# Routing of a mixture of experts: another order for the last tiles' gates, ranks and slot numbers

### What does this kernel compute?

```python
x = x + gnn(layernorm(x), W_fc, attn_l, attn_r, W_res, src, dst)   # relu(res + agg), 768 wide
xt = layernorm(x)
scores = softmax(xt @ gate_w.T)                  # 1250 x 32
topk_w, topk_idx = top_k(scores, 2)
topk_w = topk_w / (topk_w.sum(-1) + 1e-20)
h = gelu(xt @ W1[e] + b1[e]); h = gelu(h @ W2[e] + b2[e])
z = h @ W3[e] + b3[e]; out_e = z @ Wl[e] + bl[e]
x = x + sum over the two chosen e of topk_w * out_e
```

### Which lines change?

The first tile's reciprocal is computed apart from the other nine, and GpSimd's first scaling waits for it alone. ScalarE executes a square root whose result is not read ahead of the first tile's deviation. On TensorE the gates of the eighth tile (index 7) move ahead of the ninth tile's turn; the tenth tile's turn moves ahead of the ninth tile's gates; the tenth tile's gates run as four chunks, then the third trio's ranks, then two chunks; the slots of the first two trios move behind these. VectorE's copy of the turned tenth tile moves ahead of the ninth tile's search. GpSimd makes three of the third trio's six one-hots. The two parts of a number are accumulated in the same 32 columns by separate products, and VectorE's copy and sum are gone.

```diff
                 g.tensor_tensor(ex[:, lo:hi, :], lg[:, lo:hi, :], mx8[:, lo:hi, 0:1].broadcast_to([P, hi - lo, NX]),
                                 ALU.subtract).then_inc(ex_lg, 1)
 
-            def one_hots(n):
+            def one_hots(n, ks):
 
                 pool.wait_ge(rank_summed, n + 1)
                 for t in range(*TRIOS[n]):
-                    for k in range(2):
+                    for k in ks:
                         g.tensor_scalar(sla[:, t, k, :], iota_p[:, :], rank[:, t, k:k + 1], None, ALU.is_equal)\
                             .then_inc(sl_ready, 1)
 
             pool.wait_ge(rden_ready, 1)
-            for t in range(NT):
+            scale(0)
+            pool.wait_ge(rden_ready, 2)
+            for t in range(1, NT):
                 scale(t)
             for i in range(2, WSLOTS):
                 g.memset(xg[i], 0.0).then_inc(xg_zeroed, 1)
             for n in range(2):
                 numbers(n)
-                one_hots(n)
+                one_hots(n, range(2))
             numbers(2)
+            one_hots(2, range(1, 2))
 
 
             for i in range(2):
...
                 dve.wait_ge(wide_step, WEND)
             dve.sem_inc(attention_done, 1)
             link(v.tensor_scalar(rden[:, :, :], agg4[:, :, :, D], 1e-37, None, ALU.max))
-            v.reciprocal(rden[:, :, :], rden[:, :, :]).then_inc(rden_ready, 1)
+            v.reciprocal(rden[:, 0, :], rden[:, 0, :]).then_inc(rden_ready, 1)
+            v.reciprocal(rden[:, 1:NT, :], rden[:, 1:NT, :]).then_inc(rden_ready, 1)
 
 
             def x1_sum(t):
...
 
                 dve.wait_ge(rank_summed, n + 1)
                 for t in range(*TRIOS[n]):
-                    for k in range(2):
+                    for k in range(2 if n == 3 else 1):
                         v.tensor_scalar(sla[:, t, k, :], iota_p[:, :], rank[:, t, k:k + 1], None, ALU.is_equal)\
                             .then_inc(sl_last, 1)
 
...
             z9 = NT - 1
             norm2(z9)
             largest(NT - 3)
-            largest(NT - 2)
-            choices(2)
             dve.wait_ge(h2_turned, NT)
             v.tensor_copy(xgT[z9 % 2][:, 3:6, :], duo[:, 1, 0:3 * P].rearrange("p (c n) -> p c n", c=3))\
                 .then_inc(h2T_ready, 1)
+            largest(NT - 2)
+            choices(2)
             positions(2)
             one_hots(2)
             largest(z9)
...
             one_hots(3)
             link(v.tensor_copy(n_all[:, :], banks[5][:, NT * NX:(NT + 1) * NX]))
             dve.wait_ge(slots_done, 1)
-            link(v.tensor_copy(slot_f[:, :], banks[0][:, 0:NX]))
-            link(v.tensor_tensor(slot_f[:, :], slot_f[:, :], banks[0][:, NX:2 * NX], ALU.add))
-            link(v.tensor_scalar(slot_s[:, :], slot_f[:, :], 4096.0, None, ALU.add))
+            link(v.tensor_scalar(slot_s[:, :], banks[0][:, 0:NX], 4096.0, None, ALU.add))
             v.tensor_single_scalar(slot_g[:, :], slot_s[:, :], 1, ALU.logical_shift_right).then_inc(slots_ready, 1)
 
             dve.wait_ge(ex_ready, 1)
...
                 a.activation(sd2[:, t % 2:t % 2 + 1], sq[:, t % 2:t % 2 + 1], ACT.Sqrt, bias=eps[:, 0:1],
                              scale=1.0 / F).then_inc(sd2_ready, 1)
 
+            a.activation(unread2[:, :], eps[:, :], ACT.Sqrt)
             deviation2(0)
 
             def logits(t):
...
             for t in range(NT):
                 if t + 1 < NT:
                     deviation2(t + 1)
-                else:
-                    logits(t - 1)
                 act.wait_ge(h2_turned, t + 1)
                 for i in range(2 if t < NT - 1 else 1):
                     a.activation(xgT[t % 2][:, 3 * i:3 * i + 3, :],
                                  duo[:, i, 0:3 * P].rearrange("p (c n) -> p c n", c=3), ACT.Copy)\
                         .then_inc(h2T_ready, 1)
-                if 1 <= t < NT - 1:
+                if t:
                     logits(t - 1)
             logits(NT - 1)
             act.wait_ge(ex_lg, 3)
...
                     if n < 2:
                         pe.wait_ge(sl_ready, 2 * t + 2)
                     elif n == 2:
-                        pe.wait_ge(sl_last, 2 * (t - TRIOS[2][0]) + 2)
+                        pe.wait_ge(sl_last, 3)
+                        pe.wait_ge(sl_ready, 15)
                     else:
-                        pe.wait_ge(sl_last, 9)
+                        pe.wait_ge(sl_last, 6)
                     for k in range(2):
-                        ins = T.matmul(banks[0][:, 0:2 * NX], sla[:, t, k, :],
-                                       slb[:, t, k].rearrange("p i n -> p (i n)"),
-                                       start=(t + k == 0), stop=(t == NT - 1 and k == 1))
+                        for i in range(2):
+                            ins = T.matmul(banks[0][:, 0:NX], sla[:, t, k, :], slb[:, t, k, i, :],
+                                           start=(t + k + i == 0), stop=(t == NT - 1 and k + i == 2))
                 if n == 3:
                     ins.then_inc(slots_done, 1)
 
-            def gates(t):
-
-                pe.wait_ge(h2T_ready, t * 2 + 2)
-                if t:
-                    pe.wait_ge(logits_read, t)
-                for c in range(C6):
+            def gates(t, cs=range(C6)):
+
+                if cs[0] == 0:
+                    pe.wait_ge(h2T_ready, t * 2 + 2)
+                    if t:
+                        pe.wait_ge(logits_read, t)
+                for c in cs:
                     ins = T.matmul(banks[4][:, NX * (t % 2):NX * (t % 2 + 1)], xgT[t % 2][:, c, :], gateT[:, c, :],
                                    start=(c == 0), stop=(c == C6 - 1))
-                ins.then_inc(logits_done, 1)
+                if cs[-1] == C6 - 1:
+                    ins.then_inc(logits_done, 1)
 
             residual(0)
             residual(1)
...
                     residual(t + 2)
                 if t in (5, 8):
                     ranks(t // 3 - 1)
+                if t == NT - 2:
+                    gates(t - 1)
                 turn2(t)
-                if t:
+                if 1 <= t < NT - 2:
                     gates(t - 1)
+            turn2(NT - 1)
             gates(NT - 2)
-            turn2(NT - 1)
             pe.wait_ge(summed, 2 * NT)
+            gates(NT - 1, range(0, 4))
+            ranks(2)
+            gates(NT - 1, range(4, C6))
             slots(0)
             slots(1)
-            ranks(2)
-            gates(NT - 1)
+            ranks(3)
             slots(2)
-            ranks(3)
             slots(3)
 
             def bias(t, i):
```

More of the change, by code:

```diff
@@ L223, in gnn_moe_kernel @@
         sd2 = sb("sd2", [P, 2])
+        unread2 = sb("unread2", [P, 1])
         iota_p = sb("iota_p", [P, P], F16)
@@ L285, in gnn_moe_kernel @@
         slot_v = sb("slot_v", [P, 2, NX])
-        slot_f = sb("slot_f", [P, NX])
         wkp = sb("wkp", [P, NT * 2, 3], BF16)
```

### Where does the old version spend its time?

One profiled execution on the slowest core, in us unless ns is written; L12 is line 12 of the kernel. 1 busy time (PEld: TensorE's weight loads), 2 busy tenths in 40 slices (PEclk: granted clock), 3 DMA queues, 4 the chain that ended last, 5 costly groups with the idle time before them and its releaser, 6 DMA issues.

```text
span 638.1 us, 9914 instructions
## 1 busy us (share of the span) xinstructions
PE 567.7 (89%) x3125; PEld 425.0 (67%) x3125; DVE 377.7 (59%) x814; ACT 227.9 (36%) x593; POOL 285.2 (45%) x368
## 2 busy tenths in 40 slices
PE   4865799999999999969885999999999999999790
PEld 4753455555555555548874888888888888888440
DVE  6967799699988999978955222222222222222287
ACT  2771336644444444224522333333333333333100
POOL 2407777777776777057335133333333333331100
PEclk9985899999999999986955999999999999999955
DMA  7978988999888898232274499999998999994099
GB/s 246 316 313 253 311 288 306 391 369 307 311 312 279 314 313 307 72 133 98 95 254 130 142 319 351 334 329 312 329 329 317 328 332 325 321 336 150 37 364 359
DMA packets 58968, 175.97 MB, mean 276 GB/s; under 512 B 10303, under 2 KB 27095, under 8 KB 58419
## 3 DMA queue, kind: packets, MB, share of 16 engines
q1 hardware_dynamic: 40291, 96.43, 43.3%
q0 software_dynamic: 17680, 79.05, 35.0%
q10 hardware_dynamic: 960, 0.04, 0.1%
HBM read 160.84 MB, written 24.45 MB: 290 GB/s over the span
## 4 chain that ended last, share of the span: by engine, by line
PE 72%; DVE 11%; DMA 5%; issue 5%; POOL 4%; ACT 1%; SPq 1%; DVEq 0%; POOLq 0%
PE bank L1514 27%; PE bank L1695 14%; PE bank L1662 14%; PE bank L1669 9%; PE duo L1421 5%; POOL ring L549 4%; DMA ring<-edge_rows,si 2%; DVE xs L1202 2%; PE bank L1616 2%; DVE ring L971 1%; DVE aggw L950 1%; DVE bns L673 1%; PE bank L1467 1%; DVE xs L1090 1%; DMA edge_rows<-ring 1%
## 5 line engine op out<-in xcount | busy, mean ns | idle before, releaser
L1514 PE MATMUL bank<-ring,ohr 128*128 128x390 f32 x628 | 211.5, 499 | 7.0 <-DVE ring L814 7.0
L549 POOL DMA_INDIRECT ring<-edge_rows,si x157 | 159.2, 1014 | 73.4 <-PE bank L1514 28.3
L1514 PEld LDWEIGHTS bank<-ring,ohr 128*128 128x128 f32 x628 | 120.4, 193 | 93.5 <-issue 11.0
L814 DVE TENSOR_TENSOR ring<-ring,duo 128x780 f32<-128x780 f32 x157 | 147.0, 957 | 0.3 <-ACT duo L1279 0.3
L614 POOL DMA_INDIRECT y<-ring,so x32 | 32.6, 1019 | 158.1 <-DVE ring L1111 150.5
L1104 DVE TENSOR_SCALAR ring<-bank,bT 128x128 f32<-128x128 f32 x64 | 22.4, 351 | 109.1 <-PE bank L1669 106.0
L1421 PE MATMUL duo<-ident,ring 128*128 128x128 f32 x312 | 47.9, 294 | 26.1 <-DVE ring L686 11.6
L1111 DVE TENSOR_SCALAR ring<-bank,slot_v 128x384 f32<-128x384 f32 x32 | 19.8, 618 | 74.7 <-PE bank L1695 74.7
L1421 PEld LDWEIGHTS duo<-ident,ring 128*128 128x128 f32 x312 | 38.6, 152 | 29.2 <-DVE ring L971 10.2
L1268 ACT ACTIVATE ohr<-iota_p,ndm 128x128 f32<-128x128 f16 x157 | 49.6, 387 | 1.8 <-DVE flags L780 1.8
L1662 PE MATMUL bank<-ring,aggw 128*128 128x128 f32 x384 | 47.0, 281 | 0.0
(11 more groups left out here) (222 smaller groups left out, 757.1 us busy)
## 6 DMA issues: line engine op xcount, KB each, us to landing
aggw<-in_L_ffn_W SPq DMA_DIRECT2D x16, 768.0 KB, 4.7
aggw<-in_L_ffn_Wl SPq DMA_DIRECT2D x16, 768.0 KB, 9.7
aggw<-in_L_ffn_W SPq DMA_DIRECT2D x32, 256.0 KB, 6.4
ring<-y SPq DMA_DIRECT2D x9, 768.0 KB, 6.3
ring<-in_L_ffn_W SPq DMA_DIRECT2D x8, 768.0 KB, 4.7
ring<-in_L_ffn_Wl SPq DMA_DIRECT2D x8, 768.0 KB, 9.7
hres<-in_L_ffn_W SPq DMA_DIRECT2D x8, 768.0 KB, 4.7
hres<-in_L_ffn_Wl SPq DMA_DIRECT2D x8, 768.0 KB, 10.0
```

Source lines behind the costliest of these rows:

```text
L549: g.indirect_dma_start(ring[:, j % SLOTS * FX:(j % SLOTS + 1) * FX], None, h_dram, bass.IndirectOffsetOnAxis(si[:, j:j + 1], 0), bounds_ch ...
L814: v.tensor_tensor(G[:, k, :, 1:DX], G[:, k, :, 1:DX], w.unsqueeze(2).broadcast_to([P, H, D1]), ALU.mult).then_inc(mult_done, 1)
L1514: ins = T.matmul(pair(g, i), ohr[:, j % SLOTS, :], G[:, j % SLOTS, i * HH:(i + 1) * HH, 1:DX], start=(j == GROUPS[g]), stop=(j == GROUPS[g ...
```

### What were the times without the change?

| what | value |
|---|---|
| median of 3 runs (lowest, highest) | 637.99 us (637.17, 638.01) |
| the profiled execution | 639.87 us, its span 638.1 us |
| end of the attention stage (rden, in the chain) | 277.2 us |
| slots' list complete on VectorE (end of L1051) | 338.4 us |
| first gather issued; landed | 339.4 us; 343.2 us |
| TensorE, 277 to 283 us | 5.86 of 6.00 us busy, granted clock 0.72 |
| TensorE, 299 to 319 us | granted clock 1.00 |
| TensorE, 321 to 323 us | 0.85 of 2.00 us busy, granted clock 0.74 |
| TensorE, 323 to 337 us | granted clock 0.50 |

### Faster or slower?

The kernel now needs 0.78% less time.

The kernel after took 633.26 us (median of 4 runs, 632.88 to 634.30) against 638.00 us before: a ratio of 0.9922, 95% interval 0.9901 to 0.9943. In a second comparison it took 634.81 us (7 runs) against 637.52 us, a ratio of 0.9956 (0.9933 to 0.9980). The profiled execution took 634.30 us, its span 632.5 us.

A forecast was written before the change was run, and what follows sets the result against it. Between attention's end and the experts' first gather no engine is full; a serial chain through four engines bounds the time. Savings of 1.3 + 1.7 + 0.3 = 3.3 us from 638.0 us; predicted 634.4 us, range 631.8 to 636.6.

The forecast's parts named there:

- the experts only move forward: Behind the changed stretch: the experts are bound by TensorE and start earlier, with no gain of their own counted.
- Splitting the reciprocal saves 0.7 us ahead of the first sum: Ahead of GpSimd's first scaling: the 0.92 us reciprocal becomes an estimated 0.2 us for the first tile, some 0.7 us saved.
- Moving the table load saves another 0.6 us, together 1.3 us: Stretch's start: ScalarE's 1.28 us load moves into idle time, sparing VectorE's 0.62 us wait; with the split reciprocal 1.3 us.
- the first part: Start of the chain after attention: split reciprocal and moved table load together take off 1.3 us.
- The new order brings the search 1.7 us earlier: Last tile: its gates start near 329.1 us, so VectorE's search of their logits starts near 332.7 us, 1.7 us earlier.
- The shorter number saves 0.3 us: Slot's number at the end: two VectorE steps of 0.2 us each go, narrow products return 0.15 us; about 0.3 us.
- the narrow products were to give back 0.15 us: Slot's number on TensorE: twice as many narrow products cost 0.15 us of what the dropped VectorE steps save.
- A little more if TensorE keeps its clock near 321 us: Near 321 us: TensorE, less idle, may keep full clock longer; a possible extra gain given no size.
- The rival, half clock earlier and two residuals waited for, 638.0 us: New order halves TensorE's clock earlier, VectorE waits for two residuals, gain lost: 638.0 us; chance of the same time 0.1.

The follow-up runs named there:

- the tail's changes alone: Kernel after with the one reciprocal of all tiles back and no early square root, new order and shorter steps kept: 635.89 us against 637.99 us before, ratio 0.9967.

### Why the prediction held, and which step of it failed

The prediction was 634.4 us in a range of 631.8 to 636.6. Two comparisons gave 633.26 and 634.81 us, against 638.0 and 637.5 us before. The chain from the end of attention to the experts' first turn, 66.0 us in both traces before, was 62.1 and 62.0 us in both traces after.

**The main cause** is that TensorE does its share of this chain at half clock (1.2 GHz), and the change takes that slow work out of the way or ends it sooner. With the old order kept and TensorE's gaps filled with products that nobody reads, the kernel took 633.43 us against 637.52 us unfilled, as much as with the change, and the chain up to the list of slots took 57.15 us against 57.16 us in the changed kernel. With the gaps of the changed kernel filled as well, the total was the same (633.55 us). In the traces the change then still shortened the chain up to the list by 1.65 us. So of the 3.9 us that the change brings up to the list (61.07 to 57.16 us), about 2.3 us went with the slow clock. This split is rough: the filled changed kernel was at half clock in 321 to 323 us, where the filled kernel before still had full clock.

The change also shortened what lies behind the chain. From the experts' first turn to their second one it took 7.16 and 7.02 us before and 6.10 and 6.16 us after, with the full clock back sooner (before, 0.50 still in 347 to 349 us; after, 1.00 in 343 to 345 us), and 4.8 us with both kernels' gaps filled. The prediction had the experts only move forward; these 0.9 to 1.1 us were missing from its sum.

Step by step:

- *Splitting the reciprocal saves 0.7 us ahead of the first sum.* Right: VectorE's sum of the first tile came 2.85 us behind the end of attention before and 2.18 us after, in the kernels' first traces. With the gaps filled in both kernels, 0.7 us is also all that is left up to the last tile's sum (40.19 to 39.48 us).
- *Moving the table load saves another 0.6 us, together 1.3 us.* This step failed. VectorE's wait of 0.62 us went, but VectorE's step behind it took 1.85 us instead of 1.15 us. Both times that step ended 0.88 us behind the end of a GpSimd scaling: before at 286.51 us, behind 285.63 us, and with the split and the early square root alone at 284.57 us, behind 283.69 us. Measured from the end of attention this scaling ended only 0.7 us earlier (7.77 instead of 8.44 us), and VectorE with it. That GpSimd sets the step's end is read from the traces, not tested. With the split and the early square root alone, the third tile's sum came 8.45 us behind the end of attention against 9.14 us in one trace, 0.7 us in all. In another trace of the same code it came at 9.89 us, later than before, as in the first trace of the changed kernel (9.88 us); there VectorE met a GpSimd scaling in an earlier step as well (2.19 and 2.24 us). The prediction read the wait that went, and not the step behind it, which lost the same time again.
- *What made the first part right in size was something else.* The gain up to the last tile's sum was 1.7 us, because a wait of VectorE for the residual, 2.07 us, disappeared. The prediction had this wait only as a way to lose, so that its 1.3 us came near the measured 1.7 us is luck. With the old order's gaps filled the clock was at 1.00 there and the wait was gone too, so the wait came from the half clock. Before, a gap of 1.24 us ahead of the second turn was followed by half clock up to 297 us; after, TensorE worked without that gap and was at full clock by 293 us. Once, the wait also stayed away with these early pieces left out (40.23 us up to the last tile's sum, in one trace), so these pieces are not the only way to lose it.
- *The new order brings the search 1.7 us earlier.* It brought 2.0 us by the traces (15.86 to 13.85 us behind the sum), by the mechanism told: the last gates stand next to the ninth tile's and no longer behind turn and slots. They waited for the ninth tile's logits (the prediction calls them the eighth). The search then waited for nothing: VectorE came to it straight from the third trio's one-hots (330.04 to 330.81 us), while the last logits were read from 330.11 us on. So VectorE's own work now ends last there. The worth of the order hangs on the clock: with the gaps filled in both kernels it was 0.65 us (13.12 to 12.47 us).
- *The shorter number saves 0.3 us.* Right in size in every trace: 3.85 to 3.55 us. One term of it was not: the narrow products were to give back 0.15 us, which no row before shows, and the last four took 0.29 us, as the last two wide ones had. What was given back lay in VectorE's comparison of the last tile's choices, 0.36 us instead of 0.23 us.
- *A little more if TensorE keeps its clock near 321 us.* It did, a little: over 321 to 323 us the granted clock was 0.86 instead of 0.74, and the eighth tile's gates, now ahead of the ninth turn, ran before the fall (1.50 us instead of 2.61 us). This is part of the 2.0 us.
- *The rival, half clock earlier and two residuals waited for, 638.0 us.* Half of it came: in the first traces TensorE was at 0.50 in 285 to 287 us after, and at 1.00 before. But the half clock also ended earlier, and no residual was waited for.

With the tail's changes alone the kernel took 635.89 us against 637.99 us, with the split and the early square root alone 637.55 and 636.87 us against 637.99 and 638.16 us, neither clear of no change. These 2.1, 0.4 and 1.3 us do not add up to the 4.7 us of the first measurement. The second comparison's 2.7 us shows how little such totals say to the microsecond; the chain's 4.0 us is the firmer number. Why the clock returned sooner stays open. In both traces before, the gap ahead of the second turn was 1.24 and 0.91 us and the half clock lasted to 297 us; in the traces of the changed kernel and of its two parts, without filler, that gap was at most 0.69 us and the half clock had ended by 293 us. That was seen, not tested: no run changed this gap alone.

### What carries over to other kernels?

Where a serial chain crosses engines, look at TensorE's granted clock in it before counting microseconds: at half clock its pieces took 1.5 to 1.75 times as long here (gates 2.74 against 1.78 us, the experts' first turn 1.54 against 0.88 us), and a few idle products may buy what a reordering buys. A wait that ends is only gained if the step behind it keeps its length; look for what the neighbour on the other engine will be doing at the new time. Compare stage lengths within traces when totals spread by more than the effect.

### What did the runs show of the hardware?

With 12 products ahead of the first turn and 8 behind the last slots, a gap of about 2 us was followed by half clock in one kernel and by full clock in the other. In the old order TensorE was at 1.00 to 291 us, with a gap of 1.99 us ahead of the second turn, and the next products ran at 0.54 in 291 to 293 us and 0.50 behind. In the new order a gap of 2.01 us at the same place was followed by full clock (1.00 in 293 to 295 us, a turn of 0.88 us). So the length of one gap does not tell where the clock falls. The turn in the new order so filled, with the gap ahead of it:

```profile
292.68 0.88 PE L1422 MATMUL duo<-ident,ring 128*128 128x128 f32 x6 [2.01 <-DVE ring L975]
```

Ahead of the experts, 12 products behind the last slots went with full clock at their first turn in both kernels (0.88 and 0.87 us instead of 1.54 us); 8 did so in the new order (0.88 us) and not in the old (1.54 us). The Trainium skill ("TensorE: Matmul & The Clock Gate", section "What's actually happening") says that "the default state is throttled, and activity releases the throttle." With that the traces agree: TensorE fell to 0.50 after idle time and rose to 1.00 in work.

VectorE's step of 0.97 us took 2.24 us where a GpSimd scaling had started 0.04 us ahead of it. The timeline of the kernel after, VectorE's step and the next one (1.15 us before):

```profile
282.72 2.24 DVE L958 SCALAR_TENSOR_TENSOR xs<-aggw,xs 128x768 f32<-128x768 f32 x1
...
285.28 1.84 DVE L975 TENSOR_SCALAR ring<-xs,nmean,rstd 128x768 f32<-128x768 f32 x1
```

GpSimd in the same kernel, two scalings from 282.68 us on:

```profile
282.68 3.61 POOL L561 TENSOR_TENSOR aggw<-aggw,rden 128x768 f32<-128x768 f32 x2
```

The same step in the kernel before, started ahead of the next scaling (283.49 us):

```profile
283.37 0.97 DVE L954 SCALAR_TENSOR_TENSOR xs<-aggw,xs 128x768 f32<-128x768 f32 x1
```

So less than 0.2 us in the order of two starts went with 1.3 us; the third sum of that execution came 9.88 us behind the end of attention, in the second trace of the same kernel 8.54 us. The Trainium skill ("SBUF — State Buffer", section "Who interferes with whom") says that a VectorE instruction with two inputs in SBUF contends with a GpSimd instruction that reads SBUF, and that "Issue order, not op shape, decides who blocks." The 2.24 us agree with it, as do 2.19 us in a trace of the early pieces alone, where the scaling had started 0.09 us ahead; no run here took the neighbour away.
